# Two row scatters for a block in place of four, and other waits ahead of GpSimd's indirect DMAs

**Profiler page.** How to read it: one execution, slowest core, us unless ns; L and a number is a source line. 1 busy time by engine, 2 the same in 40 slices (tenths; PEclk the granted TensorE clock), 3 DMA queues, 4 the chain that set the end, 5 groups by cost and what they waited for, 6 DMA issues and landing times.

```text
span 870.6 us, 41966 instructions
## 1 busy us (share of the span) xinstructions
PE 748.4 (86%) x17106; PEld 650.6 (75%) x17106; DVE 443.4 (51%) x2572; ACT 479.5 (55%) x2839; POOL 138.9 (16%) x134
## 2 busy tenths in 40 slices
PE   6555555799999999999989999999999999998794
PEld 4444444688888888888888888888888888888794
DVE  4776767353544445454544445454545445455452
ACT  4777778354555556454545556455545555554342
POOL 1010001002011211102120111211021112123232
PEclk7555555599999999999999999999999999997998
DMA  4776767301111111111120111111111111111211
GB/s 130 196 209 190 197 187 192 123 22 28 21 31 19 34 22 27 28 21 32 19 39 16 30 22 27 31 25 25 18 37 19 31 22 29 23 19 28 34 28 23
DMA packets 35631, 49.02 MB, mean 56 GB/s; under 512 B 5713, under 2 KB 22097, under 8 KB 35409
## 3 DMA queue, kind: packets, MB, share of 16 engines
q1 hardware_dynamic: 27200, 36.53, 15.4%
q0 software_dynamic: 7968, 9.58, 7.6%
q10 hardware_dynamic: 272, 0.26, 0.1%
HBM read 35.57 MB, written 12.88 MB: 56 GB/s over the span
## 4 chain that ended last, share of the span: by engine, by line
PE 78%; DVE 8%; ACT 7%; issue 4%; DMA 2%; another core or an unknown queue 0%; POOLq 0%; SPq 0%; ACTq 0%; DVEq 0%
PE bank L474 36%; PE bank L597 23%; PE bank L619 12%; DVE state L1174 5%; ACT bank L843 5%; PE bank L628 3%; PE bank L456 1%; PE bank L576 1%; DMA arena<-w_all 1%; PE bank L568 1%; ACT w_hi L829 1%; DVE w_lo L1149 1%; DMA b_sb<-bias_in 0%; DVE arena L1102 0%
## 5 line engine op out<-in xcount | busy, mean ns | idle before, releaser
L1174 DVE TENSOR_TENSOR state<-bank,state 128x4 f16<-128x4 f32 x1024 | 166.1, 162 | 375.9 <-ACT bank L843 355.4
L474 PE MATMUL bank<-state,wh_hi 128*128 128x4 f16 (+1 forms) x4204 | 265.2, 168 | 103.9 <-DVE state L1174 98.6
L843 ACT ACTIVATE bank<-bank 128x4 f32<-128x4 f32 x1024 | 161.9, 158 | 332.3 <-PE bank L474 322.5
L474 PEld LDWEIGHTS bank<-state,wh_hi 128*128 128x128 f16 x4204 | 177.1, 99 | 194.0 <-DVE state L1174 140.6
L474 PE MATMUL bank<-state,wh_lo 128*128 128x2 f16 x4096 | 245.4, 163 | 0.0
L474 PEld LDWEIGHTS bank<-state,wh_lo 128*128 128x128 f16 x4096 | 177.6, 97 | 0.0
L835 ACT ACTIVATE state<-bank 128x4 f16<-128x4 f32 x1024 | 175.0, 171 | 2.8 <-PE bank L474 2.7
L597 PE MATMUL bank<-x_T,w_hi 128*128 128x128 f16 (+1 forms) x1856 | 155.4, 207 | 3.6 <-issue 2.1
L619 PE MATMUL bank<-arena,w_hi 128*128 128x128 f16 (+1 forms) x1600 | 141.6, 209 | 0.0
L597 PE MATMUL bank<-x_T,w_lo 128*128 128x128 f16 (+1 forms) x928 | 138.7, 207 | 0.0
L597 PE MATMUL bank<-arena,w_hi 128*128 128x128 f16 (+1 forms) x1344 | 131.5, 213 | 2.4 <-issue 2.2
(11 more groups left out here) (141 smaller groups left out, 1025.0 us busy)
## 6 DMA issues: line engine op xcount, KB each, us to landing
arena<-w_all SPq DMA_DIRECT2D x96, 256.0 KB
xrow<-expert_rows SPq DMA_DIRECT2D x82, 66.0 KB
early<-xT SPq DMA_DIRECT2D x17, 128.0 KB
expert_rows<-pad SPq DMA_DIRECT2D x8, 132.0 KB
expert_rows<-rows,slot POOLq DMA_INDIRECT x64
out<-y_sb,place_wide POOLq DMA_INDIRECT x30
out<-y_sb,place_now POOLq DMA_INDIRECT x20, 3.1
arena<-wh_in ACTq DMA_DIRECT2D x1, 256.0 KB, 4.3
```

The source lines that it names most:

```text
L474: return pe.matmul(out, w[:, k, m * P:(m + 1) * P], moving, start=False, stop=False, skip_group_check=True)
L843: act.activation(h32_at(n), preact(n), ACT.Tanh, scale=1 / SCALE).then_inc(s_h32, 1)
L1174: v.tensor_tensor(lo[:, i, :, B * tt:B * tt + B], h32_at(n).rearrange("p (c b) -> p c b", c=2), hi[:, i, :, B * tt:B * tt + B], ALU.subtra ...
```

**Old kernel.**

- median of three runs: 873.41 us
- the profiled execution: 872.37 us, span 870.6 us
- busy: TensorE, ScalarE, VectorE, GpSimd: 86%, 55%, 51%, 16%
- the chain that ended last, by engine: TensorE 78%, VectorE 8%, ScalarE 7%, issue 4%, DMA 2%
- granted TensorE clock from 174 to 750 us: full (2.4 GHz)
- two tanhs of L843 in a row, nothing between: 401.73 and 402.43 us: 0.70 us a step
- scatters L1336: 64, mean 0.934 us on GpSimd
- additions L1355, L1345: 30, mean 1.593 us; 20, mean 1.432 us

**Reference program.**

```python
# recurrence: B=2 sequences, T=1024 steps, D=H=256
xW = jnp.einsum('ntd,dh->nth', x, Wx) + b
def step(prev_h, xw_t):
    next_h = jnp.tanh(xw_t + prev_h @ Wh)
    return (next_h, next_h)
# mixture of E=8 experts, I=1024, K=2
logits = x_flat @ gate_w.T
top_v, top_i = jax.lax.top_k(logits, K)
probs = jax.nn.softmax(top_v)
combine = jnp.einsum('tk,tke->et', probs, one_hot(top_i, E))
hidden = silu(x_flat @ wge.T) * (x_flat @ wue.T)       # for each expert
acc + we[:, None] * (hidden @ wde.T)
# result: x + FFN(recurrence(x, cond))
```

**Change tried.** A block's 128 rows leave in two scatters, one for each of the two experts of a row, with 128 rows each (the first and the last, half blocks, with 64 rows each), in place of four of 64 rows. `slot` is laid out with 128 partitions for it. The steps of the period at which they stand change from 0, 3, 6, 9 to 0, 6, 12. A scatter was pinned to the tanh of the step before; now it is pinned to what ScalarE does last in that step: the copy that makes the high half of a hidden tile, the halving of a chunk of weights, or, without either, that tanh. An addition of a statically scheduled pair has its wait for the weighing first in order, then the others.

```diff
-ADD_AT, SCATTER_AT = (16, 22), (0, 3, 6, 9)
+ADD_AT, SCATTER_AT = (16, 22), (0, 6, 12)
-LAST_SCATTERS = (-10, -6, -4, -1)
+LAST_SCATTERS = (-6, -1)
...
-        return [m for m in range(n, n + 2 * PERIOD) if (m - START) % PERIOD in SCATTER_AT][:4]
+        return [m for m in range(n, n + 2 * PERIOD) if (m - START) % PERIOD in SCATTER_AT][:2]
...
     def scattered(groups):
-        return 64 * groups - 32 * (groups > 0) - 32 * (groups == NBLK)
+        return 32 * groups
...
-                    for half in range(2):
-                        op(v.tensor_copy(slot[:, half, :], st[half * R:(half + 1) * R, 2:4]))
+                    part = st if halves(g + 1) is None else st[halves(g + 1) * R:(halves(g + 1) + 1) * R]
+                    for k in range(2):
+                        op(v.tensor_copy(slot[0:part.shape[0], k:k + 1], part[:, 2 + k:3 + k]))
...
-            def scatter_rows(blk, n, at=None):
+            def pin_to(n):
+                p, o = pair_of(n)
+                half, w = divmod(o, HALF_T)
+                chunk = split_of(n // STEPS, n % STEPS)
+                if p >= 0 and w in HI_AT:
+                    pool.wait_ge(s_hhi, 2 * (2 * p + half) + HI_AT.index(w) + 1)
+                elif chunk is not None:
+                    pool.wait_ge(s_ch, chunk + 1)
+                else:
+                    pool.wait_ge(s_h32, n - FIRST)
+
+            def scatter_rows(blk, k, at=None):
-                half, k = divmod(n, 2)
+                half = halves(blk)
+                rows_in = rows[:, k, :] if half is None else rows[half * R:(half + 1) * R, k, :]
                 if at is not None:
-                    pool.wait_ge(s_h32, at - FIRST - 1)
+                    pin_to(at - 1)
                 pool.wait_ge(s_rt, RT * blk)
-                pool.indirect_dma_start(rows_dram, bass.IndirectOffsetOnAxis(ap=slot[:, half, k:k + 1], axis=0),
-                                        rows[half * R:(half + 1) * R, k, :], None).then_inc(s_sc, 16)
+                pool.indirect_dma_start(rows_dram, bass.IndirectOffsetOnAxis(ap=slot[0:rows_in.shape[0], k:k + 1], axis=0),
+                                        rows_in, None).then_inc(s_sc, 16)
...
             def add_half(p, half, weighed, added, s=s_scat):
-                pool.wait_ge(s_acc, 32)
-                pool.wait_ge(s_y, weighed)
+                if fixed(weighed):
+                    pool.wait_ge(s_y, weighed)
+                    pool.wait_ge(s_acc, 32)
+                else:
+                    pool.wait_ge(s_acc, 32)
+                    pool.wait_ge(s_y, weighed)
                 pool.wait_ge(s_scat, added)
...
                 elif half == 0:
+                    pool.wait_ge(s_y, parts(p) + 1)
                     pool.wait_ge(s_acc, 32)
-                    pool.wait_ge(s_y, parts(p) + 1)
                     pool.wait_ge(s_scat, 16 * parts(p))
```

More of the change, by code:

```diff
@@ L118, in scatter_steps, with halves @@
             return [max(n, N + k) for k in LAST_SCATTERS]
-        return [m for m in range(n, n + 2 * PERIOD) if (m - START) % PERIOD in SCATTER_AT][:4]
+        return [m for m in range(n, n + 2 * PERIOD) if (m - START) % PERIOD in SCATTER_AT][:2]
     def count_step(blk):
-        return scatter_steps(blk)[0] - 1 if blk == NBLK - 1 else scatter_steps(blk)[3] - 3
+        return scatter_steps(blk)[0] - 1 if blk == NBLK - 1 else scatter_steps(blk)[1] - 3
     def scattered(groups):
-        return 64 * groups - 32 * (groups > 0) - 32 * (groups == NBLK)
-    def pieces(blk):
-        return (2, 3) if blk == 1 else (0, 1) if blk == NBLK else (0, 1, 2, 3)
+        return 32 * groups
+    def halves(blk):
+        return 1 if blk == 1 else 0 if blk == NBLK else None
     def slice_step(p):
@@ L187, in build @@
         st = sb("st", [P, 8], F32)
-        slot = sb("slot", [R, 2, 2], I32)
+        slot = sb("slot", [P, 2], I32)
         tok = sb("tok", [P, 1], F32)
@@ L1360, in _ @@
                 p, o = pair_of(n)
-                if blk and n in scatter_steps(blk)[:len(pieces(blk))]:
-                    scatter_rows(blk, pieces(blk)[scatter_steps(blk).index(n)], n)
+                if blk and n in scatter_steps(blk):
+                    scatter_rows(blk, scatter_steps(blk).index(n), n)
                 if p >= 1 and o in ADD_AT:
@@ L1365, in _ @@
             add_static(NPAIR - 1, 0)
-            for k in pieces(NBLK):
+            for k in range(2):
                 scatter_rows(NBLK, k)
```

**After the run.** The kernel now needs 2.8% less time.

The changed kernel takes 848.33 us (median of 4 runs, 847.50 to 850.21) against 873.27 us before (872.78 to 873.74): ratio 0.9717, 95% interval 0.9698 to 0.9737, 24.9 us less. The span of the profiled execution falls from 870.6 to 845.5 us.

What follows compares the result with a forecast made beforehand. The prediction took the recurrence, 0.70 us a step, to bound the kernel where the change acts; scatters minus 20, additions minus 15 and early scatters perhaps 1 us brought 873.4 less 36.5 to 837 us, range 829 to 852.

Steps and rivals of the forecast that it cites:

- a step loses time to each indirect DMA: In the recurrence, each GpSimd indirect DMA delays a waiting tanh: 0.45 us lost for a scatter, 0.64 for an addition.
- the width of a scatter doesn't matter: A 128-row scatter's block ends no later than a 64-row one's, taken from additions; 26 scatters lose 0.12 us each.
- The way of ending slower that was named: 128-row scatters block two tanhs, losing about 1.2 us each, additions' loss unchanged: plus 8, 881 us; slower given 0.04.
- the loss is a matter of phase: Recurrence: loss depends on the DMA's start; new starts lose about 0.12 us per scatter, 0.15 to 0.2 per addition.
- one addition of 64 rows near 768 us: The cheap-phase example: a tanh passes 0.60 us after its start, the next, due at 1.30, comes at 1.48, losing 0.18.
- the same low price for every one: All 26 scatters of the steady part would lose 0.12 us each, all about 33 additions 0.18 us each.
- one blocked stretch, from 0.7 to 1.4 us: From about 0.7 to 1.4 us after an indirect DMA starts, a tanh waiting for TensorE's products can't start.
- three places: Profile excerpts: a scatter at 402.16 losing 0.45 us, an addition losing 0.64, a cheap addition losing 0.18.
- The additions gained 7.2 us, not 15: About 33 additions, starting half a microsecond earlier, go from 0.64 to 0.18 us lost: minus 15 us.
- the scatters 13.2 us in the long stretch, not 20: Steady part: 52 scatters losing 23.4 us become 26 losing 3.1 us: minus 20 us.
- The early scatters: The ten early scatters give perhaps 1 us.
- Behind the last tanh the kernel is as long as it was: The loop behind the recurrence stays as it was, with no gain counted there.

**Why the prediction was right in its range and too large in its gain.**

The forecast was 837 us, in a range of 829 to 852; the kernel took 848.3. It was faster as forecast, by 24.9 us in place of 36.5.

**The main cause.** Each indirect DMA of GpSimd holds back TensorE's signals, and so the recurrence, by an amount that depends on when it starts and, as far as the runs show, on the TensorE work around it, and not on whether a scatter writes 64 or 128 rows. Half as many scatters is the largest part of the gain: on one chip, 48 scatters of 64 rows lost 22.6 us, 24 of 128 rows at the same kind of start 12.0, and 24 at the new start 9.0. The additions' earlier start took their loss there from 20.9 to 14.5 us. With the scatters' part alone the kernel took 0.9755 of the time before, with the additions' waits alone 0.9912 of it.

**That a step loses time to each indirect DMA, and that the width of a scatter doesn't matter: right.** With wide scatters pinned to the tanh as before, one of 128 rows cost 0.47 us, as did one of 64 rows on that chip. The way of ending slower that was named, 1.2 us for a wide scatter, did not occur.

**That the loss is a matter of phase, of where in a step the DMA starts: right for most.** A scatter pinned to the copy starts 0.10 us after a tanh, as worked out, and 16 of 24 cost 0.17 to 0.21 us where 0.12 was forecast. An addition does start 0.27 us after the weighing, half a microsecond earlier, and 22 of 34 cost 0.21 to 0.28 us where 0.18 was forecast. That this price came near is in part luck. It was read from one addition of 64 rows near 768 us, of which only the second tanh was counted as late, by 0.18 us. The tanh before that one, missing from the lines read, is this:

```profile
767.22 0.16 ACT L843 ACTIVATE bank<-bank 128x4 f32<-128x4 f32 x1 [0.20 <-PE bank L474]
```

The tanh at 768.19 that was said to pass came 0.97 us after it, 0.27 us late, and that addition lost 0.45 us in all.

**The term that failed: the same low price for every one.** The prediction took one blocked stretch, from 0.7 to 1.4 us, from three places, and that a tanh due at 0.53 or 0.60 us always passes. The trace shows two stretches with a short gap: TensorE's signals due from about 0.5 us on are held to about 0.57 us, one gets through, and the rest wait to about 1.3. The new starts put the signal on that gap (due 0.51 us after an addition's start and 0.58 after a scatter's). Six of 24 scatters and six of 34 additions missed it and cost 0.71 to 0.98 us, more than the 0.44 and 0.60 of before. They lost 9.8 us together; at the cheap price they would have lost about 2.5 (6 x 0.18 + 6 x 0.24), which is 7 us of the missing ones. The additions gained 7.2 us, not 15; the scatters 13.2 us in the long stretch, not 20. The rest of what is missing are smaller sizes: 48 scatters lost 21.1 us there before and not 52 of them 23.4, an addition lost 0.60 before and not 0.64, the cheap prices were 0.06 to 0.07 us above the forecast ones, and six additions cost 0.30 to 0.57 us.

**What makes one miss the gap.** Two runs point to TensorE's work between the DMA's start and the signal. With the filler matmul of that step issued as four or five small ones instead of one, the state products starting no later, the additions lost 26.8 us instead of 14.5, and the kernel took 0.9861 of the time before and not some 0.97. With six logits matmuls moved out of the first step of a block, and two FFN matmuls moved in, the additions there fell from 0.99 to about 0.5 us. It also fits the last pairs of the stretch, whose FFN matmuls have 64 columns and are twice as many: the two scatters and three additions there that start at the new phase all cost 0.74 to 0.90 us. The four dear scatters at step 12 of the period of 24 have no more matmuls ahead of their signal than a cheap one, eight with the signal's own, but wider ones, 426 columns against about 300 ahead of the products. That is read from the traces and was not tested alone: with step 18 in place of 12 those scatters fell from 0.76 to about 0.36 us, but their start changed as well. And it isn't the whole condition. In the other runs a scatter cost 0.70 us and two additions 0.77 and 0.80 us with the same matmuls ahead of their signal, at the same start, as ones that cost 0.2 to 0.3; what made these three dear is open.

The kernel before had shown both prices at such starts: one addition there began 0.15 us after a tanh and lost 0.20 us, another 0.10 us after one and lost 0.70. So one of two was dear, and the forecast took the low price for all.

**What was left out and came in addition.** Steps with no indirect DMA near lost 2.3 us less, and the last 23 steps of the recurrence, where scatters and additions stand close together, took 2.4 us less. How much of that is the change is open: in the kernel before one of these steps took 3.07 us, and the granted clock there was 1.2 GHz, while in the changed kernel it was full. The early scatters, forecast at 1 us, brought nothing that shows: tanh 208 came 0.6 us later than before. Behind the last tanh the kernel is as long as it was, as forecast (79.3 against 80.0 us).

**Not settled.** Why TensorE's signals wait while GpSimd makes an indirect DMA, and whether the signal is late or the matmul's result, which the estimated ends of TensorE's records don't tell. The Trainium skill, SBUF — State Buffer, section "SBUF: two separate sides", has it that TensorE and ScalarE never wait on anyone at the engines' ports to SBUF. The matmuls' starts agree with that, as they are on time; what comes 0.7 us late is their signals, and no run here names the part of the chip that it lies in. The cost of an indirect DMA, then, is shown, and its mechanism isn't.

**What to carry to other kernels.**

In a latency-bound chain, an indirect DMA of an otherwise idle engine can cost the chain 0.2 to 1.0 us each, and for a scatter of 128 rows no more than for one of 64: first make fewer of them, here two of 128 rows for four of 64, and then look at where in a step they start. Read such a cost from the distance between two tanhs (or whatever ticks in the chain) and not from the busy shares, and read it for every DMA and not for two or three: the dear ones of this change were a fifth of them and took back 7 us. A wait written first in the order let GpSimd's DMA start 0.27 us after its event; as the second of three it took 0.75 us.

**What the runs showed that was not expected.**

- TensorE's signals alone are late while an indirect DMA is made, in two stretches: those due at about 0.5 us come at about 0.57 us after its start, and those due from about 0.6 us on, and some due at 0.5 to 0.6, from about 1.3 us on, mostly 0.05 to 0.11 us apart. Signals of ScalarE and VectorE in the same stretch were on time.
- In a step that an indirect DMA hits, the same filler columns in three or four more TensorE instructions cost 0.55 us (0.27 against 0.82 us), though the state products started no later.
- The kernel before took 873.3 us on one chip and 877.7 to 879.1 us on another; a cheap addition cost 0.24 us on the first and 0.27 us on the second, so that part of what differs between chips may lie in these holds.
